# Three of four image chunks as f16 products from two rotating staging buffers, and the edge rows copied first

### Which function is being tuned?

```python
def _gn(v, G=32, eps=1e-5):            # group norm: 3 channels and all pixels of an image
    ...
    return ((g - m) / jnp.sqrt(s + eps)).reshape(v.shape)

# layer 0: a depthwise 3x3 convolution, its weights made per image from the pooled _gn(x)
x = x + _L0_conv_ref(_gn(x), L0_conv_w1, ..., L0_conv_bias)
# layer 1: a depthwise 9x9 convolution with fixed weights per channel
x = x + _L1_conv_ref(_gn(x), L1_conv_diff_metric)
```

### What was edited?

`SPLIT` goes from 2 to 3: chunk 2 is also computed as three f16 products, and chunk 3 alone stays fp32. The four fp32 image buffers become two staging buffers that chunks 0, 1 and 2 use in turn (a load waits for the `x_low` of the chunk two before) and one for chunk 3. The edge rows are copied in three runs rather than four (columns' quarters 0 and 1 together, then 2, then 3). SyncE's step is reordered: the fp32 chunk, tables, chunk 0, edge run 1, chunk 1, edge run 2, then the taps, the store, chunk 2, and edge run 0 of the next unit. The level with the bias is made in the statistics block and loaded by one more DMA for each group; VectorE's `set_level` goes.

```diff
+HALO_RUNS = ((0, 2), (2, 1), (3, 1))
...
-SPLIT = 2
+SPLIT = 3
...
-        dve.tensor_copy(tables[:, 2, :], s["gmean"][:]).then_inc(tables_ready, 1)
-        dve.wait_ge(consts_loaded, 16 * 12)
+        dve.wait_ge(consts_loaded, 16 * 11)
+        dve.tensor_scalar(tables[:, 2, :], s["gmean"][:], bnvec[:, 7:8], None, ALU.add).then_inc(tables_ready, 1)
...
-    xt = [sb(f"xt{k}", [H, XB, W]) for k in range(XCHUNKS)]
+    raw = [sb(f"raw{i}", [H, XB, W]) for i in range(2)]
+    x_full = sb("x_full", [H, XB, W])
...
-    def halo_copy(edge, part, tile, w):
-
-        first = LANE * FILL * w
-        src = tile[EDGE_PIXELS[edge], :, :].rearrange("p (h t) m -> p h (t m)", h=HALVES)[:, :, first:first + LANE * FILL]
-        return halo[edge][EDGE * part:EDGE * (part + 1), :, B + first:B + first + LANE * FILL], src
+    def halo_copy(edge, part, tile, run):
+
+        first, size = (LANE * FILL * n for n in HALO_RUNS[run])
+        src = tile[EDGE_PIXELS[edge], :, :].rearrange("p (h t) m -> p h (t m)", h=HALVES)[:, :, first:first + size]
+        return halo[edge][EDGE * part:EDGE * (part + 1), :, B + first:B + first + size], src
...
+        def stage(self, k):
+            return (SPLIT * self.j + k) % 2
+
+        def stage_turn(self, k):
+            return SPLIT * LOOP // 2 * self.turn + (SPLIT * self.j + k) // 2
...
+            src = d["x_rows"][bass.ds(v.u, 1), :, XB * k:XB * (k + 1), :].rearrange("a h b w -> h (a b) w")
             if k < SPLIT:
-                need(sp, x_low, SPLIT * (v.u - 1) + k + 1)
+                need(sp, x_low[(k + 1) % SPLIT], v.u + (k == SPLIT - 1))
+                sp.dma_start(raw[v.stage(k)][:], src).then_inc(raw_loaded[v.stage(k)], 16)
             else:
-                need(sp, conv0_quad, QUADS * (v.u - 1) + XB // QB * (k + 1))
-            src = d["x_rows"][bass.ds(v.u, 1), :, XB * k:XB * (k + 1), :]
-            sp.dma_start(xt[k][:], src.rearrange("a h b w -> h (a b) w")).then_inc(x_loaded[k], 16)
+                need(sp, conv0_quad, QUADS * v.u)
+                sp.dma_start(x_full[:], src).then_inc(full_loaded, 16)
...
-        def halo_copies(v, w):
-            need(sp, lo_done, FILLS * v.u + HALVES * (w + 1))
+        def halo_copies(v, run):
+            need(sp, lo_done, FILLS * v.u + HALVES * sum(HALO_RUNS[run]))
             for edge in EDGE_PIXELS:
                 for part, tile in enumerate((tile_hi, tile_hi, tile_lo)):
-                    dst, src = halo_copy(edge, part, tile, w)
-                    sp.dma_start(dst, src).then_inc(halo_in[w], 16)
+                    dst, src = halo_copy(edge, part, tile, run)
+                    sp.dma_start(dst, src).then_inc(halo_in[run], 16)
...
-            a, n, o = Unit(turn, j), Unit(turn, j + 1), Unit(turn, j + 6)
+            a, n, w, o = Unit(turn, j), Unit(turn, j + 1), Unit(turn, j + 5), Unit(turn, j + 6)
             b = Unit(turn, j - 1)
-            if o.real and o.c == 0:
-                load_tables(o)
+            if w.real:
+                load(w, 3)
+            if o.real:
+                if o.c == 0:
+                    load_tables(o)
+                load(o, 0)
+            if a.real:
+                halo_copies(a, 1)
+            if o.real:
+                load(o, 1)
+            if a.real:
+                halo_copies(a, 2)
             if n.real:
                 load_taps(n)
-            if o.real:
-                for k in range(SPLIT):
-                    load(o, k)
-            if a.real:
-                halo_copies(a, 2)
-                halo_copies(a, 3)
             if b.real:
                 store(b)
+            if o.real:
+                load(o, 2)
             if n.real:
                 halo_copies(n, 0)
-                halo_copies(n, 1)
-            if o.real:
-                for k in range(SPLIT, XCHUNKS):
-                    load(o, k)
 
...
         def scale_x(v, k):
-            need(act, x_loaded[k], 16 * (v.u + 1))
-            need(act, table_in[v.gslot], 16 * (v.turn + 1))
+            if k < SPLIT:
+                need(act, raw_loaded[v.stage(k)], 16 * (v.stage_turn(k) + 1))
+            else:
+                need(act, full_loaded, 16 * (v.u + 1))
+            x, done = (raw[v.stage(k)], raw_scaled) if k < SPLIT else (x_full, full_scaled)
+            need(act, table_in[v.gslot], 32 * (v.turn + 1))
             for i in range(XB):
                 b = XB * k + i
-                ins = nc.scalar.activation(xt[k][:, i, :], xt[k][:, i, :], ACT.Identity,
+                ins = nc.scalar.activation(x[:, i, :], x[:, i, :], ACT.Identity,
                                            bias=table[v.gslot][:, 1, b:b + 1], scale=table[v.gslot][:, 0, b:b + 1])
-            ins.then_inc(scaled[k], 1)
+            ins.then_inc(done, 1)
 
         def high_x(v, k):
-            need(act, scaled[k], v.u + 1)
+            need(act, raw_scaled, SPLIT * v.u + k + 1)
             need(act, conv0_quad, QUADS * (v.u - 1) + XB // QB * (k + 1))
-            nc.scalar.activation(x_hi[k][:], xt[k][:], ACT.Copy).then_inc(x_high, 1)
+            nc.scalar.activation(x_hi[k][:], raw[v.stage(k)][:], ACT.Copy).then_inc(x_high, 1)
...
-            if w.real:
-                scale_x(w, 2)
-            if a.real:
                 for k in (6, 7):
                     high(a, k)
             if n.real:
             if o.real:
                 scale_x(o, 0)
                 high_x(o, 0)
+                scale_x(o, 1)
             if n.real:
                 pair(n, 0, n)
+            if o.real:
+                high_x(o, 1)
             if w.real:
                 scale_x(w, 3)
-            if o.real:
-                scale_x(o, 1)
-                high_x(o, 1)
             if n.real:
                 pair(n, 2, n)
+            if o.real:
+                scale_x(o, 2)
+                high_x(o, 2)
 
...
-            nc.gpsimd.tensor_tensor(x_lo[k][:], xt[k][:], x_hi[k][:], ALU.subtract).then_inc(x_low, 1)
+            nc.gpsimd.tensor_tensor(x_lo[k][:], raw[v.stage(k)][:], x_hi[k][:], ALU.subtract).then_inc(x_low[k], 1)
...
                 if w.real:
                     band(w, q)
-                if q == 3 and o.real:
+                if q == 0 and w.real:
+                    low_x(w, 2)
+                if q == 2 and o.real:
                     mix(o)
-                if q in (5, 7) and o.real:
-                    low_x(o, (q - 5) // 2)
+                if q in (3, 5) and o.real:
+                    low_x(o, (q - 3) // 2)
 
...
-        def set_level(v):
-            need(dve, table_in[v.gslot], 16 * (v.turn + 1))
-            dve.tensor_scalar(level[v.slot][:], table[v.gslot][:, 2, :], t["biasb"][:, bass.ds(v.u, 1)], None,
-                              ALU.add).then_inc(level_set, 1)
-
-
         def evac0(v, q):
             need(dve, conv0_quad, QUADS * v.u + q + 1)
             if q == 0:
-                need(dve, level_set, v.u + 1)
+                need(dve, table_in[v.gslot], 32 * (v.turn + 1))
                 need(dve, stripped, XCHUNKS * (v.u - 1))
-            rows = level[v.slot][:, QB * q:QB * (q + 1)].unsqueeze(2).broadcast_to([H, QB, W])
...
-                need(pe, x_low, SPLIT * v.u + chunk + 1)
+                need(pe, x_low[chunk], v.u + 1)
             else:
-                need(pe, scaled[chunk], v.u + 1)
+                need(pe, full_scaled, v.u + 1)
...
-            for pair in range(min(w + 2, PAIRS)):
-                need(pe, halo_in[pair], 16 * HALO_COPIES * (v.u + 1))
+            for run, (first, _) in enumerate(HALO_RUNS):
+                if first < w + 2:
+                    need(pe, halo_in[run], 16 * HALO_COPIES * (v.u + 1))
```

More of the change, by code:

```diff
@@ L121, in statistics_block @@
     w1rep = sb("w1rep", [C, C])
-    bnvec = sb("bnvec", [C, 7])
+    bnvec = sb("bnvec", [C, 8])
     first_of_group = sb("first_of_group", [C, G])
@@ L169, in _ @@
                          (first_of_group, d["first_of_group"]),
-                         (w2rot, d["w2rot"]), *((t[n], d[n]) for n in ("biasb", "mask0", "classes", "average", "ident"))):
+                         (w2rot, d["w2rot"]), *((t[n], d[n]) for n in ("mask0", "classes", "average", "ident"))):
             sp.dma_start(dst[:], src).then_inc(consts_loaded, 16)
@@ L350, in _ @@
     def _(pe):
-        pe.wait_ge(consts_loaded, 16 * 12)
+        pe.wait_ge(consts_loaded, 16 * 11)
         pe.wait_ge(ones_set, 1)
@@ L387, in main_block @@
     HI, LO = 1, 0
-    table = [sb(f"table{i}", [H, TABLES, B]) for i in range(2)]
+    table = [sb(f"table{i}", [H, TABLES - 1, B]) for i in range(2)]
     hidden = [sb(f"hidden{i}", [C, B]) for i in range(2)]
     w2 = [sb(f"w2_{i}", [C, GC * K0 * K0]) for i in range(2)]
-    level = [sb(f"level{i}", [H, B]) for i in range(2)]
+    level = [sb(f"level{i}", [H, GC, B]) for i in range(2)]
     x1row = [sb(f"x1row{i}", [H, B, W]) for i in range(2)]
@@ L417, in main_block @@
     pst = psum("pst", [H, BANK])
-    x_loaded = [sem(f"x_loaded{k}") for k in range(XCHUNKS)]
```

(27 more changed lines are left out.)

### What did one profiled run look like?

How to read it: one execution, slowest core, us unless ns; L and a number is a source line. 1 busy time by engine, 2 the same in 40 slices (tenths; PEclk the granted TensorE clock), 3 DMA queues, 4 the chain that set the end, 5 groups by cost and what they waited for, 6 DMA issues and landing times.

```text
span 4925.6 us, 127698 instructions
## 1 busy us (share of the span) xinstructions
PE 3756.0 (76%) x47584; PEld 3563.9 (72%) x47584; DVE 3594.2 (73%) x5173; ACT 2358.2 (48%) x4844; POOL 2939.0 (60%) x1111
## 2 busy tenths in 40 slices
PE   0000469988888888888988888888888888888896
PEld 0000468888788888888888888788878888888885
DVE  8999577777676777676776767677767777676773
ACT  0000345555455555555555555555555555555542
POOL 1000677766676667676776666666666766666650
PEclk9999989999999999899999999999999999999998
DMA  9999225666665666565566666665566566556656
GB/s 404 428 428 389 65 73 137 149 148 155 145 147 138 154 149 146 134 159 144 142 150 151 145 145 142 154 147 141 142 153 147 139 147 154 140 142 148 155 137 154
DMA packets 682120, 833.31 MB, mean 169 GB/s; under 512 B 90576, under 2 KB 656560, under 8 KB 656848
## 3 DMA queue, kind: packets, MB, share of 16 engines
q1 hardware_dynamic: 681200, 823.43, 62.3%
q10 hardware_dynamic: 224, 0.70, 0.0%
HBM read 432.69 MB, written 202.46 MB: 129 GB/s over the span
## 4 chain that ended last, share of the span: by engine, by line
PE 57%; SPq 17%; DMA 7%; issue 5%; ACT 2%; DVE 1%; POOL 1%; ACTq 0%; DVEq 0%; POOLq 0%
PE p L893 30%; PE p L935 22%; SPq L552 8%; DMA halo_top<-tile_lo 7%; PE pt L903 4%; SPq L567 3%; SPq L564 2%; SPq L527 2%; ACT xt L606 1%; PE pw L870 1%; DVE level L729 0%; ACT norm L624 0%; POOL band L696 0%; ACT tile_hi L634 0%; DVE tile_lo L809 0%
## 5 line engine op out<-in xcount | busy, mean ns | idle before, releaser
L696 POOL TENSOR_TENSOR band<-mask,wrow 128x1548 f32<-128x1548 f32 x768 | 2461.9, 3207 | 1306.9 <-PE p L893 1300.3
L935 PE MATMUL p<-taps_hi,tile_hi 128*128 128x192 f16 (+2 forms) x4224 | 1060.0, 254 | 495.5 <-DMA halo_top<-tile_lo 495.0
L606 ACT ACTIVATE xt<-xt,table 128x128 f32<-128x128 f32 x3072 | 1212.4, 484 | 235.8 <-DMA xt<-in_x_dram 235.8
L893 PE MATMUL p<-xt,band 128*128 128x127 f32 (+1 forms) x9216 | 1127.4, 279 | 20.3 <-issue 11.4
L634 ACT ACTIVATE tile_hi<-pt 128x512 f16<-128x512 f32 x768 | 443.5, 590 | 1430.5 <-PE pt L903 1430.3
L809 DVE TENSOR_TENSOR tile_lo<-pt,tile_hi 128x512 f16<-128x512 f32 x768 | 512.7, 687 | 792.8 <-ACT tile_hi L634 779.0
L893 PEld LDWEIGHTS p<-xt,band 128*128 128x128 f32 x9216 | 1063.8, 192 | 23.6 <-issue 23.6
L935 PE MATMUL p<-taps_lo,tile_hi 128*128 128x192 f16 (+2 forms) x4224 | 1064.0, 256 | 0.0
L935 PE MATMUL p<-taps_hi,tile_lo 128*128 128x192 f16 (+2 forms) x4224 | 1030.2, 256 | 0.0
L893 PE MATMUL p<-x_hi,band 128*128 128x127 f16 (+1 forms) x9216 | 900.5, 227 | 48.3 <-issue 21.3
L748 DVE STREAM_TRANSPOSE strip<-x1row 128x1024 f32<-128x1024 f32 x384 | 871.8, 2270 | 0.0
(11 more groups left out here) (137 smaller groups left out, 3753.3 us busy)
## 6 DMA issues: line engine op xcount, KB each, us to landing
piece<-in_x_dram SPq DMA_DIRECT2D x96, 2048.0 KB, 21.9
xt<-in_x_dram SPq DMA_DIRECT2D x384, 512.0 KB, 5.1
out_dram<-strip SPq DMA_DIRECT2D x384, 512.0 KB, 7.3
halo_bottom<-tile_hi SPq DMA_DIRECT2D x768, 80.0 KB, 2.5
halo_top<-tile_hi SPq DMA_DIRECT2D x768, 80.0 KB, 2.1
halo_bottom<-tile_lo SPq DMA_DIRECT2D x384, 80.0 KB, 2.1
halo_top<-tile_lo SPq DMA_DIRECT2D x384, 80.0 KB, 2.1
taps_hi<-padded_taps SPq DMA_DIRECT2D x96, 124.0 KB
```

The lines of the kernel that those rows point to most:

```text
L606: ins = nc.scalar.activation(xt[k][:, i, :], xt[k][:, i, :], ACT.Identity, bias=table[v.gslot][:, 1, b:b + 1], scale=table[v.gslot][:, 0, ...
L696: nc.gpsimd.tensor_tensor(band_words(q).rearrange("p (n a j) -> p n a j", n=n, j=K0), t["mask0"][:].rearrange("p (a j) -> p a j", j=K0).un ...
L893: ins = nc.tensor.matmul(p0[q % 2][:, b, first:last], band, x[:, image, first + dx - 1:last + dx - 1], start=n == 0, stop=n == len(work) - 1)
L935: ins = nc.tensor.matmul(dst, data, taps, start=n == 0, stop=n == len(work) - 1, skip_group_check=True)
```

### What were the times without the change?

| what | measured |
|---|---|
| time, median of 3 runs | 4928.78 us (4918.72 to 4929.13) |
| profiled execution | 4927.77 us, span 4925.6 us, mean granted clock 0.938 |
| TensorE matmul busy | 3756.0 us (76%) |
| VectorE, ScalarE, GpSimd busy | 3594.2, 2358.2, 2939.0 us |
| GpSimd band (L696), one | 3207 ns, 768 of them |
| chain that ended last | PE 57%, SyncE's queue 17%, DMA 7%, issue 5% |
| starts of SyncE's last x load of a unit (L527) in the chain | 2542.12, 2583.67, 2634.09 us |
| table and weight loads of a group (L532, L535, L537) in the chain | 2589.83 to 2591.26 us, issue 5.17 us ahead |
| conv1 bank right after its wait for the edge rows | 3.19, 1.90, 3.19 us; a later one 1.74 us |

### Faster or slower?

Change in run time: -5.8%.

The changed kernel takes 4634.05 us (median of 4 runs, 4627.02 to 4658.98) against 4924.84 us (4 runs, 4918.72 to 4929.13). The ratio is 0.942, with a 95% interval of 0.9382 to 0.9457. The profiled execution took 4627.02 us, with a span of 4625.2 us and a mean granted clock of 0.950 (0.938 before).

A forecast was written before the change was run, and what follows sets the result against it. TensorE was taken as the bound except for one wait per step, for the edge rows. The terms, 4929 - 220 - 60 - 142 - 30 + 90 = 4567 us, gave a forecast of 4565 us, between 4470 and 4690.

The forecast's parts named there:

- a wider copy that would land late: Edge rows: the wider first copy, of quarters 0 and 1 together, lands late, costing about 30 us.
- The price of the new work on GpSimd: Steps with late scales: chunk 0's low half delays band 4, 1.5 to 2 us in a third of steps, 60 us.
- an earlier start of the copies: SyncE's edge rows: copies start 1.7 us earlier in 64 steps, 3.5 in 32 with tables, saving 220 us.
- a quicker landing: Edge rows: copies no longer right behind two x loads land up to 1 us sooner, saving 60 us.
- fewer slow banks: TensorE's conv1 after the wait: less idling leaves fewer slow banks, saving some 30 us.
- two quads in each of 96 steps: TensorE behind the edge-row wait: two quads go from 2.78 to 2.04 us, saving 142 us.
- The strongest way to the other side: Two-buffer rotation holds GpSimd, bands late throughout; 5 us lost in each of 96 steps gives 5050 us; slower 0.04.

### Why the total was right and its terms were not

The prediction gave 4565 us, between 4470 and 4690, with 0.93 for faster. The measured 4634.05 us lies inside. The main cause of the gain is the one that it put first: TensorE used to wait once in every step for the edge rows, because SyncE issued the tap loads and two x loads ahead of them. With SyncE's order alone changed, the kernel before took 4660.98 us instead of 4933.69, which is 273 us, beside the 291 us of the whole change. With all of the change but the order, it took 4929.89 us, no change (ratio 0.9997, 0.9987 to 1.0008).

The terms can be set against TensorE's own busy time and its waits over the whole span (us):

| TensorE | before | order alone | whole change | whole change, GpSimd held back for the variance |
|---|---|---|---|---|
| matmul busy | 3756.0 | 3697.0 | 3591.9 | 3557.4 |
| waits for edge rows | 495.0 | 133.0 | 95.3 | 83.8 |
| waits for a band | 23.3 | 21.8 | 196.0 | 227.2 |
| waits for the variance sum | 17.8 | 17.7 | 111.8 | 17.9 |
| waits for ScalarE's normalising | 7.1 | 140.3 | 0.9 | 0.9 |
| span | 4925.6 | 4659.8 | 4625.2 | 4524.7 |

Two misses stand in it that nearly cancel, and that is luck. The wait for the edge rows fell by 400 us, where the prediction counted on 250 (220 and 60, less 30 for a wider copy that would land late). The price of the new work on GpSimd was 267 us (173 of waits for bands and 94 of waits for the variance sum), where it counted on 60. With the 164 us less of TensorE's own work that makes 297 us, and the span fell by 300.

**The edge rows.** The prediction put down 220 us for an earlier start of the copies and 60 us for a quicker landing. It took 1.7 us from a step without tables, since VectorE's low halves, which the copies wait for, were done 4.0 us after the start of the step that it read. In a plain step of the changed kernel they are done 3.0 us after the start (2503.02 against 2500.05). Part of that difference is the kind of step: it had read one that makes scales, and in the next plain step of the kernel before they came at 3.6 us (2637.69 against 2634.09). The copies were also issued faster, from the first to the issue of the last in 3.2 us instead of 4.1. A wait of about 5 us a step was taken away nearly whole. But not all of it became time. With the order alone the wait fell by 362 us, and 133 us more of waiting for ScalarE's normalising came in its place. The kernel won 273 us, less than the 310 us that the prediction had for the order (220, 60 and 30 for fewer slow banks).

**TensorE's own work.** The prediction put down 142 us for two quads in each of 96 steps at 2.04 instead of 2.78 us, and 30 us for fewer slow `conv1` banks right after the wait (3.19 us for one instead of 1.74). The quads did take 2.04 us, and TensorE's busy time fell by 164 us, near the sum of 172. The split isn't shown: with the order alone it fell by 59 us, with the mean granted clock at 0.966 instead of 0.938, and with the rest of the change by another 105 us, at 0.950. But the new waits ate this saving. With them, the rest of the change added 27 us by the medians to the order alone, which the intervals don't tell apart from nothing, and 4 us without it.

**The price on GpSimd.** The prediction named the place, the low half of chunk 0 ahead of band 4 in the steps where scales come late, and put 1.5 to 2 us on it, 60 us in all. This is the term that failed by most. TensorE's wait for a band was 6.1 us there (170.0 us in 28 waits), 173 us more in the whole span than before. ScalarE first waits for the scales, then normalises, scales and rounds chunk 0, and only then can GpSimd make the low half, with band 4 behind it. Taking the low half out of the way by one band didn't help, and the kernel took 4690.4 us. ScalarE's scaling of chunk 1 also stands ahead of what VectorE's next eviction needs, so TensorE then waited for that eviction as long, 164.6 us in 28 waits. The two waits come from one late chain, from the scales through ScalarE. What a shorter chain would give was not measured.

**What the prediction left out.** Some small VectorE operations stand still until the GpSimd instruction beside them has ended. In the kernel before, the three small operations of the variance took 0.26, 0.23 and 0.23 us, since they fell into a pause of GpSimd between two bands. The change makes a low half ahead of band 1, and with the new order that pause is gone: the three took 0.81, 3.13 and 0.61 us at the median, and TensorE waited 3.9 us for them. With GpSimd held back until the variance sum was there, they took 0.26, 0.23 and 0.22 us, and the kernel took 4537.23 us, 97 us less. The order alone brings the same stretching in another place: the small operations that make the scales took 5 us more in such a step than before, and that is the 133 us more of waiting for ScalarE in the table. In the whole change these are short again (their medians are 154 to 160 ns), so one such wait went and another came.

The Trainium skill, page "SBUF — State Buffer", section "Who interferes with whom", says that a VectorE instruction with two SBUF inputs contends with a GpSimd instruction that reads SBUF, through a pair of ports that is an exclusive lock. The trace agrees for the second and third of the three: a product of 48 elements a partition took 3.13 us and ended at 2544.41 us, with the band of GpSimd that ended at 2544.34. The same section says that on this chip a reduction never contends, and here too the trace agrees: VectorE's reduction at 2537.10 us took 0.22 us in the middle of GpSimd's low half (2535.90 to 2538.04).

The first of the three reads one tensor and a column, and it was stretched too. The sign of that could be read from the kernel before: `set_level`, also one tensor and a column, with 32 elements a partition, has a median of 1804 ns and a maximum of 9807 ns there, and one of them (2539.11 to 2540.90) ended with the band that ran from 2537.67 to 2540.87.

```profile
L729 DVE TENSOR_SCALAR level<-table,biasb x96: 229/1804/9807, 528.9 to 4735.0; 128x32 f32<-128x32 f32 x96
```

The strongest way to the other side, late bands at several places in every step, didn't come: bands are late only in the step that makes the scales, which grew from 43.0 to 50.9 us while the other two kinds fell by 9.9 and 7.9 us. What stays open is how much the f16 products are worth when nothing takes them back. The kernel with GpSimd held back is 124 us below the one with the order alone, near the 142 us, but that says little: the second carries the wait for ScalarE, the first the wait for bands, and they also differ in the buffers, the edge runs, the level and the place of the low halves.

### What carries over to other kernels?

When one engine issues all transfers in order, put first those that the bound engine waits for in this step, and loads that are needed much later behind them: here that alone was worth 5.5%. Before a term per step is multiplied by the number of steps, sort the steps by kind and look at each kind: here one in three gave back 7.9 us of the 17.8 us that the other two had won. And when work moves on GpSimd, look at which small VectorE operations with SBUF operands stand on the critical path at that moment: a wait that kept GpSimd out of their way made this kernel 97 us faster. A change that only moves work in time, as the order alone did, can bring the two together as well.

### What was not expected of the hardware?

VectorE operations of a fifth of a microsecond were stretched to the end of the GpSimd instruction beside them: 3129 ns instead of 226 for a product of 128x48 elements, up to 3200 ns instead of 224 for a SCALAR_TENSOR_TENSOR of the same shape, and 3.09 us for a product of 128x1. Where GpSimd's operations stood back to back, such an operation could wait for more than one: in the kernel before, a product of 128x1 began at 691.52 us and took 6.91 us, until the second of two bands ended at 698.41. VectorE's evictions from PSUM, with one operand in SBUF, kept to 731 ns as the mean of 768 in the changed kernel, the same as before, though GpSimd was busy for 68% of the span instead of 60%. The reduction right behind the variance operations took at most 220 ns in all six kernels.
